# Two-layer sparse graph kernel: reordered scaling of gathered rows, more unread matmuls, another order of the pairs in layer 2

## The edit

Early Z rows are scaled (ACT), picked (DVE), summed (PE) and added (DVE) one iteration of the loop later than before, in a ring of six buffers instead of four. In layer 1 DVE makes places and indices ahead of its adds and copies, PE runs `edge_list` ahead of `x1_transposed`, and ACT moves `words_below_zero` behind the second part's signs. Ahead of layer 2 there are 42 unread products instead of 20, and two per pair instead of one. Layer 2 takes pair 24 first (`FIRST_PAIR` = 24), up to pair 31, then 0 to 23; rings and semaphores count by the place in this order.

```diff
-    ZRING = 4
+    ZRING = 6
     RING2 = 12
     SRING = 4
+    FIRST_PAIR = JOBS // 4 * 2
...
+        def late_pair(j):
+            return (FIRST_PAIR + j) % PAIRS
...
 # gpsimd, layer 2
-            for t in range(TILES):
-                g, s, w = t // 2, t // 2 % SRING, t % RING2
-                if t % 2 == 0:
-                    need(pool, sums2_ready, g - SRING + 1)
-                    z_gather(z_shared[:, s, :], g, SHARED, N, row_limit, shared_gathered[s])
-                need(pool, sums2_ready, (t - RING2) // 2 + 1)
-                z_gather(z_full[:, w, :], g, t % 2 * 2 + 1, N, row_limit, full_gathered[w])
+            for j in range(PAIRS):
+                g, s = late_pair(j), j % SRING
+                need(pool, sums2_ready, j - SRING + 1)
+                z_gather(z_shared[:, s, :], g, SHARED, N, row_limit, shared_gathered[s])
+                need(pool, sums2_ready, j - RING2 // 2 + 1)
+                for i in range(2):
+                    w = (2 * j + i) % RING2
+                    z_gather(z_full[:, w, :], g, 2 * i + 1, N, row_limit, full_gathered[w])
...
 # tensor, layer 1
+                if n < TILES:
+                    edge_list(n)
                 if n >= 4:
                     x1_transposed(n - 4)
                 if n + 1 < TILES:
                     fold(n + 1, 1)
-                if n < TILES:
-                    edge_list(n)
                 if n >= 4:
                     z_of(n - 4)
-                for k in jobs_of(n - 2):
+                for k in jobs_of(n - 3):
                     first_sums(k)
...
 # tensor, layer 2 (in sums_of, then ahead of the loop)
-                unread_products(1)
+                unread_products(2)
...
-            unread_products(20)
-            for g in range(PAIRS):
-                sums_of(g)
+            unread_products(42)
+            for j in range(PAIRS):
+                sums_of(j)
...
 # scalar, layer 1
-                if n < TILES:
-                    words_below_zero(n)
                 if n >= 8 and n % QUAD == 0:
                     z_store((n - 8) // QUAD)
                 if n + 1 < TILES:
                     signs(n + 1, 1)
+                if n < TILES:
+                    words_below_zero(n)
...
-                for k in jobs_of(n - 1):
+                for k in jobs_of(n - 2):
                     first_by_value(k)
...
 # vector, layer 1
-                for k in jobs_of(n - 3):
+                diagonal_in(n, 1)
+                if n < TILES:
+                    places(n)
+                for k in jobs_of(n - 4):
                     first_add(k)
-                diagonal_in(n, 1)
                 if 3 <= n < TILES + 3:
                     moments(n - 3)
                 if n < TILES:
-                    places(n)
+                    indices(n)
+                diagonal_in(n, 2)
                 if n >= 4:
                     x1T_copy(n - 4)
                 if n >= 2 and n % 2 == 0 and n < TILES + 2:
                     value_picks(n // 2 - 1)
-                for k in jobs_of(n - 2):
+                for k in jobs_of(n - 3):
                     first_pick(k)
-                if n < TILES:
-                    indices(n)
-                diagonal_in(n, 2)
```

More of the change, by code:

```diff
@@ L321, in _ @@
                 sp.dma_start(z_pairs[:, g // 4, g % 4, :, :], zq[1][:, g % 2 * 2:g % 2 * 2 + 2, :]).then_inc(z_landed[1], 16)
-            for q in range(TILES // QUAD):
-                sp.wait_ge(result_ready, QUAD * (q + 1))
+            for k in range(TILES // QUAD):
+                q = late_pair(2 * k) // 2
+                sp.wait_ge(result_ready, QUAD * (k + 1))
                 sp.dma_start(out_quads[:, q // 2, q % 2, :, :], partial[:, QUAD * q:QUAD * (q + 1), 0:F])\
@@ L576, in _, with sums_of @@
                 .then_inc(totals_ready, 1)
[L578 to L582, removed]
+            def sums_of(j):
+                g, v, to = late_pair(j), j % 2, pair_sums[j % 3]
+                need(pe, edge_step, j - 2)
+                need(pe, pick2_ready, j + 1)
+                need(pe, rows_scaled, j + 1)
                 for i in range(2):
@@ L586, in sums_of @@
                     nc.tensor.matmul(to[:, i, 0, :], ident[:, :], partial[:, t, 0:F], start=True, stop=True)
-                    need(pe, even_shared2, (g + 1) * i)
+                    need(pe, even_shared2, (j + 1) * i)
                     shared = nc.tensor.matmul(to[:, i, :, :], pick_shared[v][lo:lo + LAST, :],
-                                              z_shared[lo:lo + LAST, g % SRING, :], start=False, stop=False,
+                                              z_shared[lo:lo + LAST, j % SRING, :], start=False, stop=False,
                                               skip_group_check=True)
@@ L595, in sums_of @@
                                          start=False, stop=False, skip_group_check=True)
-                    last = nc.tensor.matmul(to[:, i, :, :], pick_full[v][:, i, :], z_full[:, t % RING2, :],
+                    last = nc.tensor.matmul(to[:, i, :, :], pick_full[v][:, i, :], z_full[:, (2 * j + i) % RING2, :],
                                             start=False, stop=True, skip_group_check=True)
                 last.then_inc(sums2_ready, 1)
-                unread_products(1)
+                unread_products(2)
             pe.wait_ge(own_ready, TILES)
@@ L603, in _ @@
             pe.wait_ge(var_ready, TILES)
-            unread_products(20)
-            for g in range(PAIRS):
-                sums_of(g)
-                if g == 1:
+            unread_products(42)
+            for j in range(PAIRS):
+                sums_of(j)
+                if j == 1:
                     pe.wait_ge(bad_ready, 1)
@@ L735, in _, with rows_by_value @@
                     signs(n + 1, 3)
-                for k in jobs_of(n - 1):
+                for k in jobs_of(n - 2):
                     first_by_value(k)
-            def rows_by_value(g):
-                need(act, shared_gathered[g % SRING], (g // SRING + 1) * 16)
-                rows = z_shared[:, g % SRING, F:2 * F]
+            def rows_by_value(j):
+                g = late_pair(j)
+                need(act, shared_gathered[j % SRING], (j // SRING + 1) * 16)
+                rows = z_shared[:, j % SRING, F:2 * F]
                 nc.scalar.activation(rows, rows, ACT.Copy, scale=vals[:, g, SHARED:BLOCKS])
-                for t in (2 * g, 2 * g + 1):
-                    b = t % 2 * 2
+                for i in range(2):
+                    t, w = 2 * g + i, 2 * j + i
                     if t >= JOBS:
@@ L747, in rows_by_value, with above_zero, deviation2 @@
                         rows = z_late[:, t - JOBS, F:2 * F]
[L748 to L751, removed]
+                        nc.scalar.activation(rows, rows, ACT.Copy, scale=vals[:, g, 2 * i:2 * i + 1])
+                    need(act, full_gathered[w % RING2], (w // RING2 + 1) * 16)
+                    rows = z_full[:, w % RING2, F:2 * F]
+                    last = nc.scalar.activation(rows, rows, ACT.Copy, scale=vals[:, g, 2 * i + 1:2 * i + 2])
                 last.then_inc(rows_scaled, 1)
[L754 to L761, removed]
+            def above_zero(j):
+                need(act, sums2_ready, j + 1)
+                need(act, norm2_step, j - 1)
+                nc.scalar.activation(node[j % 2], pair_sums[j % 3][:, :, 0, :], ACT.Relu).then_inc(node_ready, 1)
+            def deviation2(j):
+                v = j % 2
+                need(act, var2_ready, j + 1)
                 nc.scalar.activation(std2[v][:, :, :], mv2[v][:, :, 1:2], ACT.Sqrt, bias=eps[:, :]).then_inc(std2_ready, 1)
@@ L766, in _ @@
             act.wait_ge(diag_read, TILES)
[L767 to L773, removed]
+            for j in range(PAIRS + 2):
+                if j < PAIRS:
+                    rows_by_value(j)
+                if 1 <= j < PAIRS + 1:
+                    above_zero(j - 1)
+                if j >= 2:
+                    deviation2(j - 2)
             act.wait_ge(verdict_ready, 1)
@@ L1030, in one_hot, with picks @@
                 return ve.tensor_scalar(to, row_no[:, :], rec[:, g, b, ROW:ROW + 1], None, ALU.is_equal)
-            def picks(g):
-                v = g % 2
-                need(dve, sums2_ready, g - 1)
+            def picks(j):
+                g, v = late_pair(j), j % 2
+                need(dve, sums2_ready, j - 1)
                 one_hot(pick_shared[v], g, SHARED)
@@ L1040, in picks, with edge_part @@
                 last.then_inc(pick2_ready, 1)
[L1042 to L1046, removed]
+            def edge_part(j):
+                t = 2 * late_pair(j)
+                need(dve, node_ready, j + 1)
+                need(dve, result_ready, 2 * (j - 1))
+                ve.tensor_tensor(r2[j % 2], pair_sums[j % 3][:, :, 1, :], partial[:, t:t + 2, F:2 * F], ALU.add)\
@@ L1047, in edge_part, with total, statistics @@
                     .then_inc(edge_step, 1)
-            def total(g):
-                v = g % 2
```

(38 more changed lines are left out.)

## What the kernel has to compute

```python
x = layernorm(x + 0.9 * (adj @ x) + 0.1 * h)             # layer 1
pos, neg = (adj > 0), (adj < 0)
node = concat([pos @ x, neg @ x]) @ node_weight + node_bias
edge = (adj @ x) @ edge_weight + edge_bias
x = layernorm(x + relu(node) + edge)                     # layer 2
```

## The kernel as it stood

| | |
|---|---|
| median of 3 runs | 1018.59 us (1014.6 to 1023.47) |
| profiled execution, its own time | 1022.23 us |
| its span in the trace | 1020.5 us |
| mean granted TensorE clock | 0.803 of full speed |

### Profiler output for the unedited kernel

The page is one execution under the profiler, slowest core; times in us unless marked ns, Lnnn a source line. Parts: engine busy times, 40 slices in busy tenths (PEclk is TensorE's granted clock), DMA queues, the critical chain, the costliest instruction groups (busy, mean ns, idle before and its releaser), DMA issues.

```text
span 1020.5 us, 17877 instructions
## 1 busy us (share of the span) xinstructions
PE 854.7 (84%) x6062; PEld 578.8 (57%) x6062; DVE 570.3 (56%) x2950; ACT 617.1 (60%) x738; POOL 489.1 (48%) x510
## 2 busy tenths in 40 slices
PE   2797898888878877888888888878888879999997
PEld 1565566556555655665655555655566436556564
DVE  1455666556566555575656556656656554444455
ACT  4887777768678767777767666765667112222232
POOL 2344434345444433355545445555545666455451
PEclk9988979779898988897878687887878885555569
DMA  8999999999999999999999999998983232222222
GB/s 343 412 406 407 410 407 408 409 411 406 407 408 409 406 407 405 373 386 403 408 359 403 379 347 349 360 396 328 352 332 119 72 92 72 73 64 71 68 63 66
DMA packets 68797, 316.24 MB, mean 310 GB/s; under 512 B 16536, under 2 KB 25452, under 8 KB 35936
## 3 DMA queue, kind: packets, MB, share of 16 engines
q1 hardware_dynamic: 48624, 281.89, 69.5%
q0 software_dynamic: 17920, 25.31, 8.4%
q10 hardware_dynamic: 2160, 7.87, 1.9%
HBM read 308.69 MB, written 12.58 MB: 315 GB/s over the span
## 4 chain that ended last, share of the span: by engine, by line
PE 39%; DMA 32%; POOL 8%; DVE 8%; ACT 7%; issue 6%; SPq 1%; ACTq 0%; DVEq 0%; POOLq 0%
DMA big<-in_adj 21%; PE bank L481 7%; DMA z_first<-z_rows,col 7%; PE bank L588 7%; PE bank L596 6%; ACT big L684 6%; POOL vals L407 4%; PE bank L521 3%; PE bank L464 3%; DMA vals<-in_adj,at 3%; POOL gathered L417 3%; PE bank L586 3%; PE bank L524 2%; PE bank L508 2%; PE bank L502 1%
## 5 line engine op out<-in xcount | busy, mean ns | idle before, releaser
L684 ACT ACTIVATE big<-big 128x2048 fp8e4<-128x2048 f32 x256 | 485.8, 1902 | 82.3 <-DMA big<-in_adj 79.4
L481 PE MATMUL bank<-big,bit_of 128*128 128x256 fp8e4 x2048 | 317.0, 306 | 101.3 <-ACT big L684 101.0
L407 POOL DMA_INDIRECT vals<-in_adj,at x160 | 160.3, 1002 | 362.6 <-DVE at L889 333.0
L481 PEld LDWEIGHTS bank<-big,bit_of 128*128 128x128 bf16 x2048 | 216.8, 110 | 182.6 <-ACT big L684 124.1
L417 POOL DMA_INDIRECT gathered<-in_x,col x160 | 160.8, 1005 | 48.7 <-issue 48.7
L423 POOL DMA_INDIRECT big<-z_rows,col x110 | 110.7, 1007 | 84.4 <-PE bank L596 56.2
L464 PE MATMUL bank<-bit_of,ident_b 128*128 128x512 bf16 x363 | 146.8, 436 | 0.0
L757 ACT ACTIVATE big<-bank 128x256 f32<-128x256 f32 x32 | 12.3, 383 | 127.8 <-PE bank L596 127.8
L829 DVE MAX8 keys<-bank 128x8 f32<-128x256 f32 x128 | 48.8, 423 | 59.9 <-PE bank L481 59.8
L1030 DVE TENSOR_SCALAR big<-row_no,rec 128x128 f32<-128x128 f32 x110 | 25.1, 290 | 94.6 <-PE bank L596 94.6
L905 DVE SCALAR_TENSOR_TENSOR r<-bank,xg 128x128 f32<-128x128 f32 x64 | 18.4, 288 | 105.0 <-PE bank L524 105.0
(11 more groups left out here) (135 smaller groups left out, 1243.1 us busy)
## 6 DMA issues: line engine op xcount, KB each, us to landing
big<-in_adj SPq DMA_DIRECT2D x256, 1024.0 KB, 16.0
z_rows<-zq ACTq DMA_DIRECT2D x15, 512.0 KB, 8.6
xg<-in_x SPq DMA_DIRECT2D x8, 512.0 KB, 13.0
hg<-in_L_gnn_h SPq DMA_DIRECT2D x8, 512.0 KB, 18.1
out<-partial SPq DMA_DIRECT2D x16, 256.0 KB, 2.6
vals<-in_adj,at POOLq DMA_INDIRECT x160
gathered<-in_x,col POOLq DMA_INDIRECT x160, 5.9
big<-z_rows,col POOLq DMA_INDIRECT x110, 2.8
```

The costliest lines, as they stand in the source:

```text
L407: gp.indirect_dma_start(out=vals[:, g, b:b + 1], out_offset=None, in_=adj_values, in_offset=bass.IndirectOffsetOnAxis(ap=at[v][:, b:b + 1] ...
L481: last = nc.tensor.matmul(words[i][:, hf * WORDS:(hf + 1) * WORDS], bit_of[:, j, :], sg[n % SIGNS][:, k * WORDS:(k + 1) * WORDS], start=False,
L684: nc.scalar.activation(sg[n % SIGNS][:, :], A[n % QUARTERS], ACT.Sign, scale=LIFT, saturate=False).then_inc(signed, 1)
```

## A guess before measuring

The adj stream was taken to bound later layer 1, and half-clock TensorE layer 2, with GpSimd bounding plain pairs after the change. 1018.6 - 17 - 49 = 953, put at 955 us for possible clock dips; range 932 to 1010 us.

## On the chip

New time over old: 0.9235, so faster.

The changed kernel takes 940.51 us (median of 4 runs, 939.4 to 940.95), against 1017.52 us (4 runs, 1014.6 to 1023.47) before: a ratio of 0.9235, 95% interval 0.9191 to 0.9278, or 77 us less. The ratios and their intervals, here and further down, are estimated from fast executions alone, leaving out those over 1.5% longer than the fastest of the same kernel, while the medians are taken over all, so a ratio is not the quotient of the medians beside it. The profiled execution took 940.56 us, its span is 938.8 us, and its mean granted TensorE clock 0.863 of full speed, against 0.803.

A forecast was written before the change was run, and what follows sets the result against it.

The forecast's parts named there:

- At full clock GpSimd bounds a plain pair: Layer 2: at full TensorE clock, three gathers of 1.30 us set 3.9 us per plain pair, not 5.88; 25 pairs save 49 us.
- the forecast's 3.15: Layer 2: TensorE's own time for a plain pair at full clock with the second unread product, 3.15 us.
- The late pairs (the seven with late blocks) pay 0.21 us each: Layer 2: the second unread product costs each of seven pairs with late blocks 0.21 us.
- The bridge (the unread products ahead of layer 2) covers the pause: Ahead of layer 2: 22 more unread products at about 0.21 us, 4.7 us, cover the pause of 4.12 us.
- The clock may fall again in plain pairs: Layer 2: after the late pairs TensorE waits for gathers a fifth of the time; 25 pairs cost 6.3 us each (+11).
- the forecast's way to a slower kernel: Layer 2's clock falls again and the stream gains nothing: 1032 us; slower by over 1% was given 0.06.
- the stream's gain: Later part of layer 1: 17 us saved on the adj stream; kept despite a clock fall, it gives about 1012 us.
- Scaling the rows later removes the wait: Later layer 1: scaling an iteration later removes most of ACT's 62.7 us wait, which held adj buffers; 17 us saved.
- the term of layer 1: Later part of layer 1, bound by the adj stream: 17 us taken of 21, about 8% of 265 us.

## Looking back

### Why the prediction was right

Forecast were 955 us in a range of 932 to 1010, and 940.5 us were measured. The main cause of the outcome is TensorE's clock in layer 2. Before, the clock fell to half in a pause of 4.1 us ahead of layer 2 and stayed there for about 155 us, though the engine was busy all the time. In the changed kernel it is full to the end, and layer 2 takes 133.2 us and not 187.0. With layer 1 as changed and layer 2 left as before the kernel took 993.2 us, so layer 2's edits bring 53 of the 77 us, and layer 1's the other 24 (by medians; the interval of that kernel's ratio allows layer 1 some 4 to 28 us). The profiles bear the split out: in that kernel layer 2 takes 186.8 us, as before.

- *At full clock GpSimd bounds a plain pair (one of the 25 without late blocks) at 3.9 us, which saves 49 us.* Right. The 25 plain pairs took 147 us before (833.5 to 980.65) and about 96 after (the first in 4.0 us, 24 from 839.6 to 931.7), which is 51 us. Each pair needs three gathers 1.30 us apart, and GpSimd issued them without a stop. Where TensorE bounds a plain pair at full clock, in the first ones behind the late pairs, it takes 3.4 us and not the forecast's 3.15, and that did not matter.
- *The late pairs (the seven with late blocks) pay 0.21 us each for the second unread product.* The price is right: at full clock a late pair went from 4.03 to 4.24 us. For all seven the sign is wrong, since before the first of them ran at half clock (981 to 989 us): they take 30.0 us in all against 32.2.
- *The bridge (the unread products ahead of layer 2) covers the pause.* It does: with 42 products the first sum follows at once. But the forecast made the clock hang on the bridge, and that is not so. With the 20 products of before put back the kernel took 942.2 us: the clock fell at the pause and came back in the third pair, with the late pairs in front. The late pairs brought it back with one product per pair too, at the end of layer 2 in the kernel before; whether two products could do it in plain pairs was not tried.
- *The clock may fall again in plain pairs, when TensorE waits for gathers* (the forecast's way to a slower kernel, at 1032 us, or at about 1012 with the stream's gain, a figure that leaves out 3 us which the 1032 counts). The danger is real. With the bridge alone, one unread product per pair and the natural order, the kernel took 940.2, 961.4, 977.0 and 984.5 us, and in the one that was profiled, 961.4 us, the clock fell 65 us into layer 2, shortly after a wait of 1.05 us, and returned with the late pairs. The forecast gave no reason why the clock should hold here, and counted the second product as a cost only; as far as the forecast goes, that it held was luck. With the bridge and two products in the natural order the kernel took 943.3 to 946.4 us, at full clock in the profile. These two kernels differ in nothing but the second product, though they ran on two chips. In all, the 20 executions with two products per pair (the changed kernel and four variants of it) took 950.4 us or less; of the 8 with one product and the long bridge (two kernels), 5 took 954.0 us or more. That suggests that the second product keeps the clock up. It is not shown, since only one of the long executions was profiled, and how often the clock would fail is open.
- *Scaling the rows later removes the wait, which frees adj buffers sooner; 17 us.* The mechanism is right and the term was too small. ScalarE waited 58.7 us for gathered rows before and not at all after; then it waited for adj, and its last conversion came 27 us earlier in the traces (24 us by the median of the kernel with layer 1 alone changed; with the lag alone, and layer 1 otherwise in its old order, layer 2 began 27 us earlier too). The forecast discounted the drop of DMA's share, 8% of 265 us, to 17; the whole of it would have been 21, and the rest lies in its treating the drop in GB/s as the gathers' own packets: from 359 GB/s the rate rose to 393, with the same gathers in the stream.
- *Not forecast:* the new order in layer 1 could have done most of this by itself. With the lag undone and the order kept the kernel took 947.9 us, with ScalarE's wait for rows down to 15.0 us; with the lag alone and the old order, 942.7 us. The intervals of the two ratios overlap, so the times don't rank them; in the one profile of each the first sums of layer 2 began at 814.7 us without the lag and at 806.4 with the lag alone, against 833.5 before, which makes the lag the stronger edit by those traces.

The three edits of layer 2 are worth 53 us together and a few us each when one is taken away (940.5 becomes 947.5 with one product, 944.6 in natural order, 942.2 with the short bridge; between chips such differences are hardly resolved). The forecast's sum holds because it priced the state of the clock, not the edits. It came out 14.5 us too high, and half of that or more is the term of layer 1, 17 us against 24 to 27.

The Trainium skill, in "TensorE: Matmul & The Clock Gate", section "What's actually happening", says that the default state is throttled, "and activity releases the throttle". The trace agrees only in part: fp32 pairs that kept the engine busy for 147 us did not release it, and pairs with two more full fp32 products each, otherwise the same, were followed by the release within 8 to 9 us. Its section "Wait — 56ns, not 53.3ns?" puts back-to-back matmuls of 512 columns at 426.7 ns apart when the array is cold and at 215.7 when warm. This case agrees: an unread product of 512 columns costs 0.43 us in the kernel before, and 42 in a row take 9.24 us, or 0.22 each, in the changed one.

### What to carry to other kernels

Read the granted clock by stretch, not its mean: a stretch in which TensorE is full at half clock is not bound by TensorE's work, and what counts there is what it did before the clock fell and what brought it back. Edits that may guard the same state (here no pause ahead, the pairs with more products first, unread products in the gaps) can back each other up, so taking one away says little of its worth; take all of them away but one as well, and time that kernel several times. An engine that feeds a stream in order should not reach a gathered operand before it has landed; here one more iteration of lag, with two more ring buffers, took a wait of 58.7 us away.

### What the runs showed of the hardware

- TensorE was busy for 146.5 of 147 us at the half clock (1.2 GHz) without the clock rising. In the four profiles in which it stood at half in layer 2 it rose 8 to 9 us after the first late pair had begun: in the kernel before, with layer 1 alone changed, with the bridge alone, and with the short bridge.
- It held 2.4 GHz for 88 us with the engine busy 93% of the time (81.75 of 88), and in the profiled execution with one product at 84% (74.05 of 88), with waits of at most 1.1 us. In the kernel with only the bridge it fell after such a stretch, at 84%. The four executions of that kernel took 940 to 984 us, and in the one of 961 us the profile shows the fall.
- GpSimd's indirect gathers of 128 rows mostly take 1.00 us each and start 1.30 us apart, at either level of TensorE's clock; the 96 of layer 2 take 126.5 us in a row in the changed kernel (799.4 to 925.9 us), and are what paces most of its plain pairs now.
